# Graph layer and routed experts: logits and results formed transposed, the chosen expert broadcast as a number

**Trace summary.** The page is one execution under the profiler, slowest core; times in us unless marked ns, Lnnn a source line. Parts: engine busy times, 40 slices in busy tenths (PEclk is TensorE's granted clock), DMA queues, the critical chain, the costliest instruction groups (busy, mean ns, idle before and its releaser), DMA issues. The chain is left out here.

```text
span 2307.6 us, 28863 instructions
## 1 busy us (share of the span) xinstructions
PE 2141.4 (93%) x10686; PEld 1039.1 (45%) x10686; DVE 1328.6 (58%) x2463; ACT 1045.2 (45%) x2040; POOL 1244.3 (54%) x481
## 2 busy tenths in 40 slices
PE   7998769999999999999999999999877998999998
PEld 3555434444444444444444445444323333455555
DVE  4222458877777777777776767665444555122222
ACT  0222225555555556656665656566543445111112
POOL 2000115668688889888898888986535754000000
PEclk9998679999999999999999999999997999999998
DMA  8562212110100000000000000000124000434320
GB/s 307 207 234 68 81 33 54 32 34 21 32 20 20 20 20 7 18 13 19 13 4 18 10 19 11 15 9 19 25 75 139 19 10 1 178 143 148 141 64 7
DMA packets 44809, 133.02 MB, mean 58 GB/s; under 512 B 8312, under 2 KB 21784, under 8 KB 38232
## 3 DMA queue, kind: packets, MB, share of 16 engines
q1 hardware_dynamic: 44296, 130.80, 17.2%
q10 hardware_dynamic: 384, 0.52, 0.1%
HBM read 101.87 MB, written 8.98 MB: 48 GB/s over the span
## 5 line engine op out<-in xcount | busy, mean ns | idle before, releaser
L963 DVE TENSOR_REDUCE a_tops<-ap_slot 128x1 f32<-128x512 f32 (+3 forms) x1428 | 891.6, 673 | 375.2 <-PE ap_slot L1081 266.4
L889 ACT ACTIVATE a_probs<-ap_score 128x512 f32<-128x512 f32 x1404 | 775.6, 597 | 612.5 <-PE ap_score L1101 571.9
L1081 PE MATMUL ap_slot<-kst,a_qst 96*128 96x512 f32 (+3 forms) x1568 | 600.9, 408 | 52.3 <-DVE a_tops L963 25.9
L1101 PE MATMUL ap_score<-a_qst,kst 98*128 98x512 f32 x1404 | 626.4, 453 | 7.1 <-DMA a_qst<-shift_scratch 6.2
L833 POOL TENSOR_TENSOR a_pair_sum<-a_probs 128x2048 f32<-128x2048 f32 (+3 forms) x139 | 464.3, 3340 | 255.8 <-ACT a_probs L889 254.7
L838 POOL TENSOR_TENSOR a_pair_sum<-a_pair_sum,a_probs 128x2048 f32<-128x2048 f32 (+1 forms) x142 | 571.5, 4025 | 39.7 <-ACT a_probs L889 20.8
L1101 PEld LDWEIGHTS ap_score<-a_qst,kst 98*128 98x128 f32 x1404 | 267.2, 192 | 357.8 <-issue 307.0
L1115 PE MATMUL ap_o<-a_probs,vals 128*32 128x512 f32 (+3 forms) x3520 | 402.2, 529 | 3.2 <-ACT a_probs L889 2.2
L1081 PEld LDWEIGHTS ap_slot<-kst,a_qst 96*128 96x128 f32 x1568 | 302.3, 197 | 140.3 <-DVE a_tops L963 81.4
L1860 PE MATMUL mp_near<-moe_adj,z 128*128 128x512 f32 (+1 forms) x364 | 170.8, 587 | 0.0
L269 PE MATMUL gp_near<-g_adj,xn 128*128 128x512 f32 (+1 forms) x364 | 153.2, 574 | 16.0 <-DVE xn L170 16.0
(11 more groups left out here) (208 smaller groups left out, 1589.5 us busy)
## 6 DMA issues: line engine op xcount, KB each, us to landing
g_adj<-adj_main SPq DMA_DIRECT2D x12, 1792.0 KB, 6.8
moe_adj<-adj_main SPq DMA_DIRECT2D x12, 1792.0 KB, 6.7
g_adj<-adj_main SPq DMA_DIRECT2D x12, 1536.0 KB, 6.2
moe_adj<-adj_main SPq DMA_DIRECT2D x12, 1536.0 KB, 6.5
a_qst<-a_q_high SPq DMA_DIRECT2D x184, 64.0 KB, 2.0
a_qst<-a_q_low SPq DMA_DIRECT2D x96, 64.0 KB, 2.0
o_scratch<-a_o_tile SPq DMA_DIRECT2D x24, 256.0 KB, 2.4
x_o_in<-o_scratch SPq DMA_DIRECT2D x20, 256.0 KB, 5.3
```

Of the source, the lines that this page charges most:

```text
L889: act.activation(probs[t % PROBS][:, :, j * P:(j + 1) * P], ps_score[k % 3][:].rearrange("p (e s) -> p e s", e=NE), ACT.Exp).then_inc(prob ...
L963: dve.tensor_reduce(to, at, X, ALU.max).then_inc(slot_free, 1)
L1081: last = pe.matmul(to[:, i * keys:(i + 1) * keys], qst[u % QBUFS][0:3 * HD, e + i, j * P:(j + 1) * P], kst[0:3 * HD, n, (b if diagonal els ...
L1101: last = pe.matmul(to, kst[0:ROWS, n, key_tile * P:(key_tile + 1) * P], qst[u % QBUFS][0:ROWS, :, j * P:(j + 1) * P], start=True, stop=Tru ...
```

**Timings so far.**

| | before |
|---|---|
| median of three executions | 2314.11 us (2313.42 to 2322.44) |
| profiled execution, its own time | 2309.55 us |
| span in the profile | 2307.6 us |
| TensorE (PE) busy | 93% |
| VectorE (DVE) busy | 58% |
| ScalarE (ACT) busy | 45% |
| mean granted TensorE clock | 0.958 of full speed |

**Reference program.**

```python
def _L1_gnn_ref(h, adj, W1, W2, b):
    node = h @ W1
    hw = jnp.einsum('nc,kcf->nkf', h, W2)
    x = jnp.einsum('nk,nkf->nf', node, hw)
    x = adj @ x
    x = x + node @ b
    return jax.nn.relu(x)
...
    logits = xf @ router_w.T + router_b
    idx = jnp.argmax(logits, axis=-1)
    w1t = jnp.take(W1, idx, axis=0)
    h = jnp.einsum('nd,ndh->nh', xf, w1t) + jnp.take(b1, idx, axis=0)
    h = jax.nn.relu(h)
    w2t = jnp.take(W2, idx, axis=0)
    out = jnp.einsum('nh,nhd->nd', h, w2t) + jnp.take(b2, idx, axis=0)
    out = jax.nn.relu(out)
...
x = x + _L1_gnn_ref(_layernorm(x, axis=-1), adj, L1_gnn_W1, L1_gnn_W2, L1_gnn_b)
x = x + _L1_ffn_ref(_layernorm(x, axis=-1)[None], L1_ffn_router_w, L1_ffn_router_b, L1_ffn_W1, L1_ffn_b1, L1_ffn_W2, L1_ffn_b2)[0]
```

**Patch.** The selection by matmul goes. The index of the chosen expert is copied 128 columns wide as a bfloat16 number, four matmuls with an identity turn it into a bank where every partition holds each node's index (`pick`), and VectorE compares that with the expert that owns each hidden unit and multiplies by the hidden units in the same instruction. The router's logits are formed as one matmul of 512 columns with the experts on the partitions, get their bias on ScalarE and are turned back by four transposes. The results are formed the same way, as nine matmuls of 512 columns (the bias among them) in the step of the choice, are copied by ScalarE and turned back in the next step. The normalisation uses the statistics instructions of VectorE, with the reciprocal root as a logarithm and an exponential on ScalarE. The sums stay in `xres`, from which the result is stored. Three blocks that a loop executed are now written out, and the closing has an order of its own. The hidden units have three banks of PSUM in place of two.

```diff
-    ("ident", P, P), ("ones_row", 1, P), ("routerT", P, ME), ("router_b", 1, ME), ("iota", P, ME),
-    ("w1", P, ME * MH), ("b1", P, EC), ("w2", P, EC * D), ("b2", ME, D), ("rep", ME, ME * MH),
-    ("node_b", NODE_K, D),
+    ("ident", P, P), ("routerT", P, ME), ("router_b", ME, 1), ("experts", ME, 1), ("owner", P, EC),
+    ("w1", P, ME * MH), ("b1", P, EC), ("w2", P, EC * D), ("b2", ME, D), ("node_b", NODE_K, D), ("row_eps", P, 1),
...
+        def run(step, closing):
             step((0, QT), None, None)
             step((1, QT), (0, QT), None)
             step((2, QT), (1, QT), (0, QT))
-            with eng.Fori(3, NB) as b:
+            for b in range(3, NB):
                 step((b, QT), (b - 1, QT), (b - 2, QT))
             step((NB, LT), (NB - 1, QT), (NB - 2, QT))
-            step(None, (NB, LT), (NB - 1, QT))
-            step(None, None, (NB, LT))
+            closing((NB, LT), (NB - 1, QT))
...
+            def norm(link, b, nt):
+                rows = xres[:, b * QT:b * QT + nt, :]
+                dve.wait_ge(near_turned, b + 1)
+                link(dve.scalar_tensor_tensor(rows, ps_turn[:, 0:nt * D].rearrange("p (t d) -> p t d", d=D), 0.0,
+                                              rows, ALU.max, ALU.add))
+                for j in range(nt):
+                    last = dve.bn_stats(stats[:, j, :], xres[:, b * QT + j, :])
+                link(last)
+                for j in range(nt):
+                    last = dve.bn_aggr(moments[:, j, :], stats[:, j, :])
+                last.then_inc(var_ready, 1)
+                dve.wait_ge(std_ready, b + 1)
+                for j in range(nt):
+                    last = dve.tensor_scalar(h[:, j, :], xres[:, b * QT + j, :], moments[:, j, 0:1], moments[:, j, 1:2], ALU.subtract, ALU.mult)
+                last.then_inc(h_ready, 1)
...
-                link(dve.tensor_copy(expert[:, tiles], where[:, tiles, 0]))
-                for j in range(nt):
-                    ins = dve.tensor_scalar(onehot[:, j, :], w["iota"], expert[:, j:j + 1], None, ALU.is_equal)
-                link(ins)
-                dve.nop().then_inc(onehot_ready, 1)
+                dve.tensor_copy(wide[:, tiles, :], where[:, tiles, 0:1].to_broadcast([P, nt, P])).then_inc(wide_ready, 1)
...
+            def hidden(b, nt):
+                width = nt * P
+                dve.wait_ge(picked, b + 1)
+                dve.tensor_scalar(ohT[:, 0:width], ps_pick[0:ME, 0:width], w["experts"], None, ALU.is_equal)\
+                    .then_inc(ohT_ready, 1)
                 for c in range(EC):
                     dve.wait_ge(hid_relu, b * EC + c + 1)
-                    dve.wait_ge(sel_ready, b * EC + c + 1)
-                    dve.tensor_tensor(hsel[:, c, 0:nt * P], ps_sel[c % 2][:, 0:nt * P], hid[:, c, 0:nt * P],
-                                      ALU.mult).then_inc(hid_chosen, 1)
...
+                if choice:
+                    link = Links(dve, links, choice[0] * LINKS, spare[:])
+                    norm(link, *choice)
...
+            def scales(b, nt):
+                var = moments[:, 0:nt, 1]
+                act.wait_ge(var_ready, b + 1)
+                act.activation(var, var, ACT.Ln, bias=w["row_eps"]).then_inc(log_ready, 1)
+                act.wait_ge(log_ready, b + 1)
+                act.activation(var, var, ACT.Exp, scale=-0.5).then_inc(std_ready, 1)
+            def inputs(b, nt):
+                width = nt * P
+                act.wait_ge(h_turned, b + 1)
+                act.copy(hT[:, 0:width], ps_turn[:, 0:width]).then_inc(hT_ready, 1)
+                act.wait_ge(routed, b + 1)
+                act.activation(logT[:, 0:width], ps_logits[0:ME, 0:width], ACT.Identity, bias=w["router_b"])\
+                    .then_inc(logT_ready, 1)
+            def hidden(b, nt, banks):
+                for c in range(EC):
+                    act.wait_ge(hid_ready, b * EC + c + 1)
+                    act.activation(hid[:, c, 0:nt * P], ps_hid[c % banks][:, 0:nt * P], ACT.Relu,
+                                   bias=w["b1"][:, c:c + 1]).then_inc(hid_relu, 1)
+            def results(b, nt):
+                act.wait_ge(out_ready, b + 1)
+                act.copy(outT[:, 0:nt * P], ps_out[:, 0:nt * P]).then_inc(outT_ready, 1)
...
             def route(b, nt):
                 pe.wait_ge(hT_ready, b + 1)
+                pe.matmul(ps_logits[0:ME, 0:nt * P], w["routerT"], hT[:, 0:nt * P], start=True, stop=True).then_inc(routed, 1)
+            def turn_logits(b, nt):
+                pe.wait_ge(logT_ready, b + 1)
                 for j, cols in enumerate(columns(nt)):
-                    to = ps_logits[:, j * ME:(j + 1) * ME]
-                    pe.matmul(to, hT[:, cols], w["routerT"], start=True, stop=False)
-                    last = pe.matmul(to, w["ones_row"], w["router_b"], start=False, stop=True)
+                    last = pe.transpose(ps_logits[:, j * ME:(j + 1) * ME], logT[:, cols], w["ident"][0:ME, 0:ME])
                 last.then_inc(logits_ready, 1)
             def hidden(b, nt, c):
-                wait(pe, hid_relu, b * EC + c - 1)
-                pe.matmul(ps_hid[c % 2][:, 0:nt * P], w["w1"][:, c * P:(c + 1) * P], hT[:, 0:nt * P],
+                if c >= BANKS:
+                    pe.wait_ge(hid_relu, b * EC + c - BANKS + 1)
+                pe.matmul(ps_hid[c % BANKS][:, 0:nt * P], w["w1"][:, c * P:(c + 1) * P], hT[:, 0:nt * P],
                           start=True, stop=True).then_inc(hid_ready, 1)
-            def turn_choice(b, nt):
-                pe.wait_ge(onehot_ready, b + 1)
+            def pick(b, nt):
+                pe.wait_ge(wide_ready, b + 1)
                 for j, cols in enumerate(columns(nt)):
-                    last = pe.matmul(ps_turn[0:ME, cols], onehot[:, j, :], w["ident"], start=True, stop=True)
-                last.then_inc(onehot_turned, 1)
-            def select(b, nt, c):
+                    last = pe.matmul(ps_pick[:, cols], wide[:, j, :], ident16[:], start=True, stop=True)
+                last.then_inc(picked, 1)
+            def expert_out(b, nt, c):
                 if c == 0:
-                    pe.wait_ge(ohT_ready, 2 * b + 1)
-                wait(pe, hid_chosen, b * EC + c - 1)
-                pe.matmul(ps_sel[c % 2][:, 0:nt * P], rep16[:, c * P:(c + 1) * P], ohT16[:, 0:nt * P],
-                          start=True, stop=True).then_inc(sel_ready, 1)
-            def expert_out(b, nt):
-                pe.wait_ge(hid_chosen, (b + 1) * EC)
-                pe.wait_ge(ohT_ready, 2 * b + 2)
-                wait(pe, out_added, b)
+                    wait(pe, out_added, b)
+                    pe.wait_ge(ohT_ready, b + 1)
+                    pe.matmul(ps_out[:, 0:nt * P], w["b2"], ohT[:, 0:nt * P], start=True, stop=False)
+                pe.wait_ge(hid_chosen, b * EC + c + 1)
+                last = pe.matmul(ps_out[:, 0:nt * P], w["w2"][:, c * D:(c + 1) * D], hsel[:, c, 0:nt * P],
+                                 start=False, stop=(c == EC - 1))
+                if c == EC - 1:
+                    last.then_inc(out_ready, 1)
+            def turn_out(b, nt):
+                pe.wait_ge(outT_ready, b + 1)
                 for cols in columns(nt):
-                    for c in range(EC):
-                        pe.matmul(ps_out[:, cols], hsel[:, c, cols], w["w2"][:, c * D:(c + 1) * D], start=(c == 0), stop=False)
-                    last = pe.matmul(ps_out[:, cols], ohT[:, cols], w["b2"], start=False, stop=True)
-                last.then_inc(out_ready, 1)
+                    last = pe.transpose(ps_out[:, cols], outT[:, cols], w["ident"])
+                last.then_inc(out_turned, 1)
...
-                if final:
-                    expert_out(*final)
                 if not choice:
                     adj_products(products, 0, NT)
                     return
+                closes = products[0] == NB
                 near_rows(*choice)
-                adj_products(products, 0, 8)
+                adj_products(products, 0, 2)
+                if final:
+                    turn_out(*final)
+                adj_products(products, 2, 6)
                 turn_h(*choice)
-                adj_products(products, 8, 10)
+                adj_products(products, 6, 8)
                 route(*choice)
+                adj_products(products, 8, 9)
+                turn_logits(*choice)
                 for c in range(EC):
                     hidden(*choice, c)
-                    if c > 0:
+                    if c < EC - 1:
                         adj_products(products, 9 + c, 10 + c)
-                turn_choice(*choice)
+                adj_products(products, 16, 17)
+                pick(*choice)
                 adj_products(products, 17, 19)
                 for c in range(EC):
-                    select(*choice, c)
-                    if c > 0:
-                        adj_products(products, 17 + c + 1, 17 + c + 2)
-                adj_products(products, 26, NT)
-            run(pe, step)
```

(129 more changed lines are left out.)

1 line of the change is left out of this document (removed).

**After the run.** The edit saved 2.6% of the run time.

| | before | after |
|---|---|---|
| median | 2315.38 us (4 runs) | 2258.56 us (4 runs, 2250.75 to 2262.65) |
| ratio | | 0.9739, 95% interval 0.9713 to 0.9765 |
| profiled execution, its own time | 2309.55 us | 2259.86 us |
| span in the profile | 2307.6 us | 2258.1 us |
| graph stage, from its first product to the end | 341.9 us | 281.9 us |

The kernel is faster by 2.6%, 56.8 us by the medians. In the trace the graph stage is 60.0 us shorter.

The account below looks back on a forecast made before the run. TensorE was taken to bound the graph stage, busy throughout a 48.70 us full step. Savings of 32 us in five steps, 20 in the closing and 1 at the start sum to 53: 2314 to about 2261 us, 2249 to 2276 in 8 of 10 cases.

Parts of the forecast that it names:

- The selection: Full step: without the eight selecting matmuls between products, 8 x 0.50 = 4.0 us go.
- the turning of the choice: Full step: turning the choice in bfloat16 saves an estimated 0.4 us.
- the router: Full step: small matmuls become one of 0.88 us and four short transposes; an estimated 1.3 us saved.
- the transposed results: Full step: 9.30 us for four tiles become 8.6 with nine matmuls and four transposes; 0.7 us saved.
- The prediction's way to a slower kernel: Full steps: hand-over waits of some 5 us and a falling clock lose 10 us each; about 2332 us, slower chance 0.02.
- The closing: After the full steps: 68.2 us become an estimated 48, 20 saved.
- one of its reasons: Closing: results now run beside the products and the chain of the last block; part of the 20 us saved.
- the five steps: Five full steps with a choice: 6.4 us saved a step, 32 us in all.
- the smaller weight conversion at the start: Start of the kernel: a smaller weight conversion gives 1 us.

Follow-up runs that it names:

- the plain order: Kernel after, closing reordered: all eight result matmuls of the block before the last ahead of the last normalisation, turnings moved accordingly; 2257.28 us in one execution.

**Why the prediction was right, and where its steps were off.**

**The main cause is that TensorE has less work in the full steps, and above all the selecting matmuls that are gone.** The graph stage is bound by TensorE, which is busy in all of a full step before (48.77 of 48.77 us) and after (41.87 of 41.87). Each of the five full steps lost 6.90 us, 34.5 of the 60.0 us that the trace shows for the stage, and another 21.8 came from the closing, the stretch behind the last full step. With the selection alone replaced in the kernel before, the stage was 24.3 us shorter.

**The selection was the largest part, as predicted; the turning of the choice was mis-sized.** A product is a float32 matmul of 512 columns with the adjacency matrix; a selection is one of the eight small bfloat16 matmuls that spread the chosen expert over the hidden units. The prediction read 1.38 us from one product to the next with a selection between them, against 0.88 without, and took 4.0 us off a step for the eight selections, and 0.4 for the turning of the choice: 4.4 together. (The 0.88 was a mean of eight products whose first took 1.05, behind a matmul of 16 rows; the others took 0.86.) With the selection and the turning of the choice alone replaced in the kernel before, a step fell by 4.96, to 43.81 us. In the chain of a step before, the selections and their seven products lasted 9.83 us:

```profile
2067.84 0.99 PE mp_turn L1823 x8
2068.83 1.91 PE mp_near L1860 x4
2070.74 0.53 PE mp_sel L1832 x2
...
2080.57 2.02 PE mp_out L1842 x16
```

Seven products alone are 7 x 0.86 = 6.0, so the selections cost 3.8 us, near the 4.0. Another 0.91 us of the 4.96 go with the turning of the choice, in place of 0.4: it took 0.99 us and made the two products behind it take 1.91 and not 1.72, and the new one takes 0.22 and costs the products behind it 0.05. The last 0.24 is in the first result matmuls, which took 1.78 us there in place of 2.02.

**What made a selection dear was in large part the change of shape.** With the same eight bfloat16 matmuls padded by zero rows from 32 to 128, the spacing fell from 1.38 to 1.08 us and the whole kernel ran at 0.9958 (0.9932 to 0.9983) of the time before. So a selecting matmul costs 0.52 us among float32 matmuls of 128 rows when it has 32 rows, and 0.22 when it has 128. The product beside it took 1.05 and not 0.86: 0.19 us of the 0.30 are paid by the neighbour, 0.10 by the selection itself. The Trainium skill says on the page "TensorEngine Tiling (Array Packing)", section "Key Properties", that "Changing tiling mode (not just tile) drains the TensorE". If the 32 rows are such a mode, which no view here shows, the padding should help by that rule, and the trace agrees with its 1.38 against 1.08 us. The Trainium skill's page "TensorE: Matmul & The Clock Gate", section "Why this matters for your kernels", gives a single matmul of 32 rows the same time as one of 128. In this stream it took more, 0.52 against 0.22 us with what it cost its neighbour, and the measurement decides.

**Logits and results came near the predicted sum, but by two errors that cancel.** The prediction took 1.3 us for the router and 0.7 for the transposed results, 2.0 a step. What is left of a step's gain beside the replaced selection is 6.90 - 4.96 = 1.94 us. Neither part was run alone, so each is read from the chain of a step. The router before, with the two hidden matmuls behind it, which take 1.72 us when nothing disturbs them; the last line is the same place in the next step:

```profile
2052.28 0.14 PE mp_logits L1810 x2
...
2054.77 1.91 PE mp_hid L1817 x4
...
2103.53 2.84 PE mp_hid L1817 x4
```

and after, with a product and a hidden matmul of 0.86 us between and behind its parts:

```profile
2053.95 0.98 PE mp_logits L1847 x2
2054.93 1.05 PE mp_near L1899 x2
2055.99 0.36 PE mp_logits L1852 x4
2056.35 1.05 PE mp_hid L1859 x2
```

The router cost 2.49 + 0.19 = 2.68 us and costs 0.98 + 0.36 + 2 x 0.19 = 1.72: 0.96 saved and not 1.3. The results took 9.62 us (2080.57 to 2090.19) and take 8.55 with their turning (nine matmuls 8.11, which is 2073.13 to 2086.40 less the six products between them, and four transposes 0.44): 1.07 saved and not 0.7; 0.24 of it is the part that the replaced selection alone had already given. The turning of the products' rows, which stood behind the results, fell by another 0.15, from 0.59 to 0.44.

**The waits that would have made it slower did not come.** The prediction's way to a slower kernel was new waits of some 5 us a step at the hand-overs to ScalarE. TensorE is busy in all of a step after, so the normalisation, the logits and the copied results hid behind the products.

**The closing came out near its estimate, but one of its reasons was wrong.** The prediction gave 20 us to results that run beside the products and the chain of the last block, and to fewer links. The closing went from 67.9 to 46.1 us, 21.8. With the results put back one step later and a plain closing order it was 49.9 us, and with the plain order alone 50.1: that results are formed in the same step is worth nothing here. The order of the closing is worth 4.0 us, part of it by the clock, which was 0.56 and 0.59 in two windows of 2 us with the plain order. The other 18 us came with less work for TensorE (57.7 us busy before, 42.8 with the plain order), shorter chains and a higher clock (a mean of 0.87 before, of 1.00 and 0.90 in the two parts of the closing with the plain order). How the 18 us divide among these no run shows; when unused matmuls filled TensorE's wait in the last block of the kernel before, the half clock only moved, and the time stayed. The chain of waits in the last stretch before:

```profile
2278.55 0.70 DVE m_out L1746
2279.28 0.44 DVE m_x L1711
...
2282.68 0.70 PE mp_turn L1803 x2
...
2286.16 6.84 PE mp_hid L1817 x16
...
2293.59 0.37 ACT m_ohT L1774
...
2298.03 3.78 PE mp_out L1842 x16
```

and after:

```profile
2241.31 0.44 DVE xres L1715
...
2243.80 0.44 PE mp_turn L1842 x2
...
2246.18 3.22 PE mp_hid L1859 x14
...
2249.55 0.48 DVE m_ohT L1746
...
2250.17 0.67 PE mp_out L1874 x2
```

From the last block's sum to the turning of its normalised rows there were 4.13 us (2278.55 to 2282.68, with the addition of the block before ahead of it), and there are 2.49, of which TensorE fills 1.68 with the last two result matmuls of the block before. From the turned choice to the results there were 4.4 us of selecting and multiplying in turn (2293.59 to 2298.03), and there are 0.6 (2249.55 to 2250.17). Eight hidden matmuls took 6.84 us at half clock, and seven take 3.22 at full clock.

The replaced selection alone did not shorten the closing. With it the closing kept its 67 us: TensorE stood still for 2.16 us in one block and 3.70 in the last until VectorE had made all eight comparisons, and the clock was 0.50 in the last results. A transposed result matmul needs only one of the eight parts, and so starts behind the first one. That the transposition makes a difference is read from the two chains; it was not run alone, and the clock is a rival that was not separated.

**The sum.** The prediction said 53 us; the stage gave 60.0 in the trace and the medians 56.8. Two terms were small: 2.5 us in the five steps, 1.8 in the closing. Another 3.3 us are clock dips in the profile before, for which the prediction had no term. For the smaller weight conversion at the start the prediction set 1 us; the conversion went from 0.69 to 0.24 us, and stands ahead of the first product, outside the 60.0. The 0.4 of the first block are the same products at a clock of 0.91 in place of 0.90. So the way was right and several sizes were not, and that 2261 us lies 2.4 from the median is in part luck: the stage gave 7 us more than the sum, the medians only 3.8.

**The clock dips stood behind the router.** In the four profiles with the router's small matmuls (the kernel before, and its variants with the padding, with the replaced selection and with the unused matmuls), the full steps have nine falls of the clock from 1.00 to 0.50. Each begins in the first hidden matmuls behind the router, one of them at the router's end; the two hidden matmuls then take 2.84 to 3.56 us in place of 1.91, and TensorE was busy all through the router's 2.49 us before them. Eleven other passes of the router in the full steps kept the clock at 1.00. In the three profiles with the router as one matmul of 512 columns no full step has one. So the router may be worth more than its own time; no run changed it alone, and this is not shown.

**What to carry to other kernels.**

When TensorE is busy in the whole step, price each small matmul by the spacing of its neighbours in the chain and not by its own duration, and compare it with an undisturbed run of the same neighbours. A small matmul of another number of rows set between large ones cost more itself here (0.10 us) and made the large one behind it dearer (0.19 us); try to pad it to the full rows, to gather such matmuls in one place, or to let an engine with time to spare do the work. In a closing with nothing left to overlap, read the length of the chain, whether the next engine can start on the first part or has to wait for all of them, and the clock of each stretch.

**What the runs showed that was not expected.**

- Four bfloat16 turnings of 128 rows and 128 columns, set between float32 products after, took 0.22 us together, and the three products behind them 2.63 us, 0.05 more than three undisturbed ones. A change of type between matmuls of 128 rows and 128 columns costs nearly nothing here; a selection of 32 rows costs 0.19 us in the product behind it.
- Filling the one long wait of TensorE in the closing before kept the clock at 1.00 there, but it stood at 0.50 in the last 11.6 us; a busy stretch was no guarantee for the next one.
